# Joining the two recurrences of a decayed attention into one scan, and adding its residual on GpSimd

### What is the reference?

```
# first: the cumulative layer
qkv = rms(x) @ w_qkv.T;  q, k = rms(q), rms(k);  w = exp(k)
y = sigmoid(q) * cumsum(w * v) / (cumsum(w) + 1e-6)
u, g = split(y @ w_swiglu.T);  out = x + u * silu(g) @ w_out.T
x = layernorm(x + out)

# second: the decayed layer, k = x, v = ctx_2048, per channel, step by step over the tokens
no = max(o, u + k);        A = exp(o - no);       E = exp(u + k - no)
y  = (A * p + E * v) / (A * q + E)
no2 = max(w + o, k);       A2 = exp(w + o - no2); E2 = exp(k - no2)
p, q, o = A2 * p + E2 * v, A2 * q + E2, no2
x = layernorm(x + y)
```

### Which lines change?

The layout: the running maximum and `u + k` share one buffer, so do the numerator and the denominator, and the decay is written twice, for a scan of 520 elements that makes both at once. Three pairs of DVE operations on 256 elements become three operations on 512. The DVE scan now needs the products of POOL. POOL adds the turned `x` (the keys) to the turned y, and PE transposes the sum, with no residual matmul. The order: on ACT the exponentials of both layers stand one tick earlier; on DVE the joined scan stands first in its tick and the reciprocal of the decayed layer two ticks later; on POOL the sum stands ahead of the other pieces of its tick.

```diff
@@ -2058,7 +2058,7 @@
             "pe": [(at, self.gate_pe(c)) for c, at in gates] + [(0, self.turn_x_pe), (8, self.past_pe), (17, self.out_pe(0)), (2, self.project_pe),
                    (11, self.turn_y_pe), (19, self.out_pe(1))],
             "act": [(at, self.gate_act(c)) for c, at in gates] + [(11, self.turn_y_act), (0, self.turn_x_act), (21, self.scale_act), (2, self.square_act),
-                    (0, self.square_x_act), (6, self.exp_act)],
+                    (0, self.square_x_act), (5, self.exp_act)],
             "dve": [(at + 1, self.gate_dve(c)) for c, at in gates] + [(20, self.stats_dve), (7, self.weighted_dve), (9, self.den_dve), (10, self.y_dve)],
             "pool": [(3, self.scales_pool), (20, self.tail_shift_pool)],
             "sp": [],
@@ -2088,27 +2088,29 @@
         self.wseq, self.useq = wk("w_columns", [P, R, T1]), wk("u_columns", [P, R, SEQ])
         self.kb = [wk(f"keys{s}", [P, R, T1]) for s in (0, 1)]
         self.vb = [wk(f"values{s}", [P, R, SEQ]) for s in (0, 1)]
-        self.ob = wk("running_max", [P, R, T1])
-        self.uk, self.no = wk("u_plus_k", [P, R, SEQ]), wk("max_now", [P, R, SEQ])
+        self.ou = wk("running_max_and_u_plus_k", [P, 2, R, T1])
+        self.ob, self.uk = self.ou[:, 0], self.ou[:, 1, :, 0:SEQ]
+        self.no = wk("max_now", [P, R, SEQ])
         self.d2 = [wk(f"decay_arg{s}", [P, R, SEQ]) for s in (0, 1)]
         self.dd = [wk(f"exp_args{s}", [P, 2, R, SEQ]) for s in (0, 1)]
         self.k2 = [wk(f"key_arg{s}", [P, R, SEQ]) for s in (0, 1)]
-        self.a2, self.b2, self.ev2 = wk("decay", [P, R, T1]), wk("key_weight", [P, R, T1]), wk("weighted", [P, R, T1])
-        self.ae = wk("now_weights", [P, 2, R, SEQ])
-        self.pb, self.qb = wk("numerator", [P, R, T1]), wk("denominator", [P, R, T1])
-        self.ev, self.ap, self.aq = wk("e_v", [P, R, SEQ]), wk("a_p", [P, R, SEQ]), wk("a_q", [P, R, SEQ])
-        self.num, self.den, self.rden = wk("num", [P, R, SEQ]), wk("den", [P, R, SEQ]), wk("rden", [P, R, SEQ])
+        self.a2, self.eb = wk("decay_twice", [P, 2, R, T1]), wk("weighted_and_key_weight", [P, 2, R, T1])
+        self.ae = wk("decay_now_e_v_and_weight_now", [P, 3, R, SEQ])
+        self.pq = wk("numerator_and_denominator", [P, 2, R, T1])
+        self.apq, self.nd, self.rden = wk("decayed_now", [P, 2, R, SEQ]), wk("num_and_den", [P, 2, R, SEQ]), wk("rden", [P, R, SEQ])
         self.yT = [wk(f"yT{s}", [P, R, SEQ]) for s in (0, 1)]
+        self.sT = [wk(f"x_plus_yT{s}", [P, R, SEQ]) for s in (0, 1)]
         B = p.bank
         self.bT = self.bY = B[7]
         self.tail_from_bank()
         self.v_loaded = p.transfers("c_loaded", 1)
-        self.args = st("args", 7); self.exped = st("exped", 4); self.pv = st("weighted", 2)
-        self.ys = st("o_ready", 8)
-        self.zeroed = p.once("zeroed", 8); self.set_up = p.once("set_up", 4)
+        self.args = st("args", 6); self.exped = st("exped", 4); self.pv = st("weighted", 2)
+        self.ys = st("o_ready", 5)
+        self.sT_ready = st("y_summed")
+        self.zeroed = p.once("zeroed", 6); self.set_up = p.once("set_up", 4)
 
     def setup_pool(self, pool):
-        fill = [(t[:], self.NEG) for t in (self.wseq, *self.kb)] + [(t[:], 0.0) for t in (self.a2, self.b2, self.ev2, self.pb, self.qb)]
+        fill = [(t[:], self.NEG) for t in (self.wseq, *self.kb)] + [(t[:], 0.0) for t in (self.a2, self.eb, self.pq)]
         for t, value in fill:
             pool.memset(t, value).then_inc(self.zeroed.sem, 1)
 
@@ -2144,6 +2146,7 @@
         act.wait_ge(self.x_turned.sem, self.x_turned.all(t))
         if begun(t - 2):
             act.wait_ge(self.args.sem, self.args.all(t - 2))
+            act.wait_ge(self.sT_ready.sem, self.sT_ready.all(t - 2))
         self.nc.scalar.copy(self.kb[s][:, :, 1:], self.bT[:, 0:D].rearrange("p (r t) -> p r t", r=self.R)).then_inc(self.xT_ready.sem, 1)
 
 
@@ -2157,17 +2160,16 @@
             link = Links(dve.wait_ge, self.args, t)
             if part == 0:
                 dve.wait_ge(self.xT_ready.sem, self.xT_ready.all(t))
-                link(v.tensor_tensor_scan(flat(self.ob), flat(self.wseq), flat(self.kb[s]), self.NEG, ALU.add, ALU.max))
+                link(v.tensor_tensor_scan(self.ob.rearrange("p r t -> p (r t)"), flat(self.wseq), flat(self.kb[s]), self.NEG, ALU.add, ALU.max))
                 if begun(t - 2):
                     dve.wait_ge(self.exped.sem, self.exped.all(t - 2))
                 link(v.tensor_tensor(self.d2[s][:], prev, cur, ALU.subtract))
                 link(v.tensor_tensor(self.k2[s][:], k, cur, ALU.subtract))
-                link(v.tensor_tensor(self.uk[:], k, self.useq[:], ALU.add))
+                link(v.tensor_tensor(self.uk, k, self.useq[:], ALU.add))
             else:
                 link.k = 4
-                link(v.tensor_tensor(self.no[:], prev, self.uk[:], ALU.max))
-                link(v.tensor_tensor(self.dd[s][:, 0], prev, self.no[:], ALU.subtract))
-                link(v.tensor_tensor(self.dd[s][:, 1], self.uk[:], self.no[:], ALU.subtract))
+                link(v.tensor_tensor(self.no[:], prev, self.uk, ALU.max))
+                link(v.tensor_tensor(self.dd[s][:], self.ou[:, :, :, 0:SEQ], self.no[:].unsqueeze(1).to_broadcast([P, 2, self.R, SEQ]), ALU.subtract))
                 link.close()
         return go
 
@@ -2179,9 +2181,9 @@
             act.wait_ge(self.pv.sem, self.pv.all(t - 1))
         for h in range(DH):
             at = slice(2 * h, 2 * h + 2)
-            ac.activation(self.a2[:, at, 1:], self.d2[s][:, at, :], ACT.Exp, bias=self.w[:, h:h + 1]).then_inc(self.exped.sem, 1)
-        ac.activation(self.b2[:, :, 1:], self.k2[s][:], ACT.Exp).then_inc(self.exped.sem, 1)
-        ac.activation(self.ae[:], self.dd[s][:], ACT.Exp).then_inc(self.exped.sem, 1)
+            ac.activation(self.a2[:, :, at, 1:], self.d2[s][:, at, :].unsqueeze(1).to_broadcast([P, 2, 2, SEQ]), ACT.Exp, bias=self.w[:, h:h + 1]).then_inc(self.exped.sem, 1)
+        ac.activation(self.eb[:, 1, :, 1:], self.k2[s][:], ACT.Exp).then_inc(self.exped.sem, 1)
+        ac.activation(self.ae[:, 0:3:2], self.dd[s][:], ACT.Exp).then_inc(self.exped.sem, 1)
 
 
     def values_pool(self, pool, t, s):
@@ -2189,45 +2191,46 @@
         pool.wait_ge(self.v_loaded.sem(t), self.v_loaded.all(t))
         if begun(t - 1):
             pool.wait_ge(self.ys.sem, self.ys.all(t - 1))
-        pool.tensor_tensor(self.ev2[:, :, 1:], self.b2[:, :, 1:], self.vb[s][:], ALU.mult).then_inc(self.pv.sem, 1)
-        pool.tensor_tensor(self.ev[:], self.ae[:, 1], self.vb[s][:], ALU.mult).then_inc(self.pv.sem, 1)
+        pool.tensor_tensor(self.eb[:, 0, :, 1:], self.eb[:, 1, :, 1:], self.vb[s][:], ALU.mult).then_inc(self.pv.sem, 1)
+        pool.tensor_tensor(self.ae[:, 1], self.ae[:, 2], self.vb[s][:], ALU.mult).then_inc(self.pv.sem, 1)
 
     def y_dve(self, part):
         def go(dve, t, s):
             v = self.nc.vector
-            flat = lambda a: a[:].rearrange("p r t -> p (r t)")
             link = Links(dve.wait_ge, self.ys, t)
+            flat = lambda a: a[:].rearrange("p i r t -> p (i r t)")
+            both = lambda a: a.unsqueeze(1).to_broadcast([P, 2, *a.shape[1:]])
             if part == 0:
                 dve.wait_ge(self.exped.sem, self.exped.all(t))
-                link(v.tensor_tensor_scan(flat(self.qb), flat(self.a2), flat(self.b2), 0.0, ALU.mult, ALU.add))
-                link(v.tensor_tensor(self.aq[:], self.ae[:, 0], self.qb[:, :, 0:SEQ], ALU.mult))
-                link(v.tensor_tensor(self.den[:], self.aq[:], self.ae[:, 1], ALU.add))
+                dve.wait_ge(self.pv.sem, self.pv.all(t))
+                link(v.tensor_tensor_scan(flat(self.pq), flat(self.a2), flat(self.eb), 0.0, ALU.mult, ALU.add))
+                link(v.tensor_tensor(self.apq[:], both(self.ae[:, 0]), self.pq[:, :, :, 0:SEQ], ALU.mult))
+                link(v.tensor_tensor(self.nd[:], self.apq[:], self.ae[:, 1:3], ALU.add))
             elif part == 1:
                 link.k = 3
-                link(v.reciprocal(self.rden[:], self.den[:]))
+                link(v.reciprocal(self.rden[:], self.nd[:, 1]))
             else:
                 link.k = 4
-                dve.wait_ge(self.pv.sem, self.pv.all(t))
-                link(v.tensor_tensor_scan(flat(self.pb), flat(self.a2), flat(self.ev2), 0.0, ALU.mult, ALU.add))
-                link(v.tensor_tensor(self.ap[:], self.ae[:, 0], self.pb[:, :, 0:SEQ], ALU.mult))
-                link(v.tensor_tensor(self.num[:], self.ap[:], self.ev[:], ALU.add))
                 if begun(t - 2):
-                    dve.wait_ge(self.y_ready.sem, self.y_ready.all(t - 2))
-                link(v.tensor_tensor(self.yT[s][:], self.num[:], self.rden[:], ALU.mult))
+                    dve.wait_ge(self.sT_ready.sem, self.sT_ready.all(t - 2))
+                link(v.tensor_tensor(self.yT[s][:], self.nd[:, 0], self.rden[:], ALU.mult))
                 link.close()
         return go
 
 
```

(29 more changed lines are left out.)

### What did one profiled run look like?

One profiled execution on the slowest core, in us unless ns is written; L12 is line 12 of the kernel. 1 busy time (PEld: TensorE's weight loads), 2 busy tenths in 40 slices (PEclk: granted clock), 3 DMA queues, 4 the chain that ended last, 5 costly groups with the idle time before them and its releaser, 6 DMA issues.

```text
span 4613.1 us, 87910 instructions
## 1 busy us (share of the span) xinstructions
PE 4375.4 (95%) x32596; PEld 3081.7 (67%) x32643; DVE 3192.0 (69%) x5962; ACT 2112.9 (46%) x4518; POOL 1511.4 (33%) x3106
## 2 busy tenths in 40 slices
PE   8999998899989999897899999999998999999999
PEld 6776997455547777776466666666665666666666
DVE  5667337788878788888555555555555777676698
ACT  4556113355554443343455555555553444444465
POOL 1112004433312233332344444444442323333243
PEclk9999999899999999999899999999998999999999
DMA  1003003444411100000000000000001000000000
GB/s 47 2 24 99 1 1 74 103 91 92 91 41 36 62 22 9 8 8 8 33 1 1 1 1 1 1 1 1 1 1 61 8 11 8 10 8 8 2 18 19
DMA packets 118791, 117.09 MB, mean 25 GB/s; under 512 B 22688, under 2 KB 110560, under 8 KB 113248
## 3 DMA queue, kind: packets, MB, share of 16 engines
q1 hardware_dynamic: 116656, 108.45, 9.2%
q10 hardware_dynamic: 1712, 3.02, 0.2%
HBM read 93.85 MB, written 16.78 MB: 24 GB/s over the span
## 4 chain that ended last, share of the span: by engine, by line
PE 81%; DVE 12%; ACT 3%; issue 2%; POOL 1%; DMA 1%; SPq 0%; DVEq 0%; POOLq 0%; ACTq 0%
PE banks L2535 15%; PE banks L2932 6%; PE banks L1312 5%; PE banks L2785 5%; PE banks L3149 4%; PE banks L798 4%; PE banks L1480 3%; PE banks L1295 3%; PE banks L2003 3%; PE banks L1188 3%; PE banks L2601 2%; PE banks L827 2%; PE banks L3018 2%; PE banks L3118 1%; PE banks L2701 1%
## 5 line engine op out<-in xcount | busy, mean ns | idle before, releaser
L301 POOL TENSOR_TENSOR var_eps<-mean_var,ln_eps 128x1 f32<-128x1 f32 x384 | 76.3, 199 | 1050.7 <-DVE mean_var L297 915.5
L1352 ACT ACTIVATE exps<-banks 128x512 f32<-128x512 f32 x512 | 284.7, 595 | 216.6 <-PE banks L1295 216.5
L1200 DVE TENSOR_REDUCE neg_max<-banks 128x4 f32<-128x1024 f32 x256 | 309.4, 1210 | 84.2 <-PE banks L1188 84.0
L2589 DVE TENSOR_TENSOR q_normed<-banks,factors 128x512 f32<-128x512 f32 x256 | 176.4, 689 | 251.7 <-POOL factors L2579 251.7
L2556 ACT ACTIVATE squares<-banks 128x512 f32<-128x512 f32 x256 | 153.0, 597 | 394.9 <-PE banks L2535 394.9
L2003 PE MATMUL banks<-yT,w_swiglu 128*128 128x128 f32 x2048 | 250.5, 276 | 29.8 <-DVE hidden L2027 28.5
L2579 POOL TENSOR_TENSOR factors<-mean_squares,minus_half 128x4 f32<-128x4 f32 x256 | 258.4, 1010 | 21.5 <-POOL mean_squares L2575 0.3
L2003 PEld LDWEIGHTS banks<-yT,w_swiglu 128*128 128x128 f32 x2048 | 240.6, 192 | 36.1 <-issue 32.9
L2535 PE MATMUL banks<-wq,x_turned 128*128 128x512 f32 x512 | 249.1, 609 | 2.2 <-ACT x_turned L2515 1.9
L2932 PE MATMUL banks<-wq,xT 128*128 128x512 f32 x512 | 244.0, 599 | 1.8 <-DVE q_normed L2963 1.8
L2785 PE MATMUL banks<-w_proj,yT 128*128 128x256 f32 x1024 | 242.2, 380 | 3.2 <-ACT yT L2768 3.1
(11 more groups left out here) (381 smaller groups left out, 10970.3 us busy)
## 6 DMA issues: line engine op xcount, KB each, us to landing
contextT<-in_ctxT SPq DMA_DIRECT2D x96, 128.0 KB, 2.5
parts_context<-parts SPq DMA_DIRECT2D x96, 64.0 KB, 2.5
parts_x<-parts SPq DMA_DIRECT2D x96, 64.0 KB, 2.0
stack<-parts_context SPq DMA_DIRECT2D x32, 192.0 KB
stack<-parts_x SPq DMA_DIRECT2D x32, 192.0 KB
stack<-in_c_fill SPq DMA_DIRECT2D x8, 640.0 KB, 14.9
context<-in_ctx SPq DMA_DIRECT2D x64, 64.0 KB, 2.2
context<-in_ctx SPq DMA_DIRECT2D x32, 128.0 KB, 2.3
```

The costliest lines, as they stand in the source:

```text
L1200: v.tensor_reduce(self.mx[s][:, :, 2 * i:2 * i + 2].rearrange("p h g -> p g h"), self.bM[i % 2].rearrange("p g (h c) -> p g h c", h=DH), A ...
L1352: self.nc.scalar.activation(self.e[n % 8][:], self.bE[self.slot(t, n) % 2].rearrange("p (l c) -> p l c", l=DH), ACT.Exp, scale=self.TOK ** ...
```

### What were the times without the change?

| | |
|---|---|
| median of 3 runs | 4622.79 us (4619.88 to 4623.41) |
| the profiled execution | 4614.87 us, span 4613.1 us |
| granted TensorE clock, mean | 0.982 |
| PE busy | 4375.4 us (95%) |
| DVE busy | 3192.0 us (69%) |
| ACT busy | 2112.9 us (46%) |
| POOL busy | 1511.4 us (33%) |

### Did it help?

New time over old: 0.9939, so faster.

The kernel after takes 4592.7 us (median of 4 runs, 4592.28 to 4596.83), beside 4623.1 us for the kernel before on the same chip: ratio 0.9939, 95% interval 0.9926 to 0.9951, 30 us less.

What follows compares the result with a forecast made beforehand. DVE with its wait was taken to set the pace, PE close behind. The joined scan 0.26 us earlier and 0.7 us less to y made about 1.0 us per tile, 30 us over some 30 tiles: 4593 us, range 4574 to 4614.

Steps and rivals of the forecast that it cites:

- ACT's order: On ACT in the woven layers: decayed exponentials earlier, so the weighted values come about 0.5 us sooner per tile.
- What bounds the kernel: Woven-layer tile of 17.94 us: DVE, with its 1.43 us wait for weighted values, sets the pace; PE is close behind.
- PE's wait for y: In each woven-layer tile before the change, PE stands 0.43 us for y.
- DVE's shorter work: On DVE: three joined pairs save about 0.2 us each, the scan of 520 about 0.1: 0.7 us per tile.
- the stretch from the start of the joined scan to the end of y: On DVE: loses a 1.79 us reciprocal, gains 1.1 us of wider scan and operations: 0.7 us less.
- POOL's chain: On POOL: sum (about 0.69 us), scales, tails, products run as one chain; the joined scan starts only 0.26 us earlier.
- moving the residual from PE to POOL: PE loses the residual matmul and two transposition passes, about 0.65 us; POOL adds the residual in about 0.69 us.
- The sum: Whole kernel: about 1.0 us saved per tile over some 30 steady tiles, 30 us, giving 4593 us.

### Why the total was right and its cause was not

**The main cause.** The kernel became 30 us faster because ACT does the exponentials of both layers one tick earlier, so that DVE no longer stands 1.43 us per tile before the weighted product (the cumulative layer's values times their exponential), for which ACT gave the exponential late. With ACT's order alone in the old kernel it took 4587.9 us against 4618.8 (ratio 0.9928, 0.9913 to 0.9943), 17.11 us per tile. With everything of the change except ACT's order it took 4632.0 us (ratio 1.0025, 1.0016 to 1.0034), 18.50 us per tile. The whole change gives 17.30, the old kernel 17.94. So on top of ACT's order the joined operations, the moved reciprocal and the sum on POOL cost 0.19 us per tile, and without it 0.56. In whole times ACT's order alone (0.9928) and the whole change (0.9939) have overlapping intervals; the 0.19 us is the steady difference of tile periods in the traces.

**What bounds the kernel.** The prediction said that DVE with its wait for ACT sets the pace, with PE close behind. That was right: without the wait a tile falls by 0.83 us and not by 1.43, and then PE, busy 16.40 of 17.11 us, has a single gap of 0.71 us. The prediction counted PE's wait for y, 0.43 us, and not the larger one, 1.06 us for DVE's gated product.

**ACT's order.** The prediction named it, as the weighted values 0.5 us sooner. Measured from the end of y, the weighted product starts 9.81 us later in the old kernel, 9.26 in the new one and 9.03 with ACT's order alone: 0.55 us sooner in the whole change, so the size was right there. But this term was booked behind DVE's shorter work and then half cancelled against POOL, so that only 0.26 us of it stood in the sum, where alone it is worth 0.83 us per tile, more than the whole change.

**DVE's shorter work.** The prediction reckoned that joining takes 0.7 us of work per tile from DVE, and that the stretch from the start of the joined scan to the end of y gets 0.7 us shorter, since a reciprocal leaves it. The stretch did: it takes 6.97 instead of 7.74 us. The durations hold too (512 elements 0.69 us, the scan of 520 1.24 us for two of 0.70 to 0.76). But DVE's busy time fell by 0.27 us per tile and not by 0.7. With the residual on PE instead of POOL it fell by 0.50 (15.18 against 15.68), so 0.23 us of it are lost where POOL's sum and DVE meet. The step that failed is the one from there to the gain: against ACT's order alone, joining, reordering and sum together win nothing. The shorter stretch is in the main work moved and not saved: the reciprocal of 1.75 us now stands behind y, in place of the numerator's scan, product and addition, and the decayed y starts 1.82 us after the end of y instead of 1.69. In the new layout the joining itself is worth something: with the joined operations split again the kernel took 4610.1 us, 17.76 us per tile, 0.46 us more.

**POOL's chain.** The prediction named it, put the joined scan 0.26 us earlier after y than the old scan, and gave the sum 0.69 us. The scan came 0.12 us later (10.33 us after the end of y, 10.21 before), which is 0.38 us off: the sum took 1.13 us, 0.44 more than reckoned, and DVE waits 0.58 us for POOL's second product. The scales, which began 0.74 us after y in the old kernel, begin 3.43 us after it; but not all of that is the sum's, as the squares that they need end only 2.41 us after y in the new kernel. With the residual back on PE and no sum on POOL the wait is gone and a tile takes 17.11 us (4582.6 us, ratio 0.9915), although PE is busy 16.31 us of it instead of 15.78. So moving the residual from PE to POOL relieved an engine that did not bind and loaded one that then did.

**The sum.** Forecast were 1.0 us per tile over 30 tiles; measured 0.64 us: 0.77 us less from the scan to y, and 0.12 us more from y to the scan. Over 30 tiles that would be 19 us. The total of 4593 us was met (4592.7) by luck, because the gain outside the undisturbed tiles was left out: 8.8 us in five tiles in or right behind which DVE works for the following layer and 3.4 us while the pipeline fills, beside 14.9 us in 23 undisturbed tiles. Two errors cancelled.

**Which exponential counts.** Moving only the decayed layer's exponentials in the old kernel gave 4597.2 us and 17.34 us per tile. Moving only the cumulative layer's gave 4637.9 us and 18.65: it puts the decayed exponentials and the decayed scaling later, on which DVE's scan (1.50 us) and PE's transposition (1.03 us) then wait, so nothing is gained; and it brings POOL's products beside DVE's scan, which makes DVE busy 0.65 us longer, and that is nearly all of the 0.71 us lost. The pair gives 17.11.

### What carries over to other kernels?

When a change joins operations, moves work between engines and also shifts entries in a list, price the shift first: an entry that waits on an in-order engine holds everything behind it, and here two shifted entries were worth more than the rest together. Move work to another engine only after you have read when that engine's next dependent piece is due; POOL was 33% busy over the program, and still its few pieces formed the one chain that the joined scan waited for. Look also at what the moved piece will run beside: its length on paper (0.69 us) was not its length there (1.13 us). A right total is no proof of its terms: run the cheapest part of the change alone.

### What did the runs show of the hardware?

The sum on POOL took 1.13 us at the median and 0.68 us at the least, while POOL's products of the same size took 0.69 and 0.73 us. It starts 0.05 us after a DVE scan with both inputs in SBUF, and ends 0.48 us after that scan; the DVE subtraction that follows takes 0.72 us instead of 0.42. With only the cumulative exponentials moved, the product on POOL met the DVE scan in the same way and took 1.13 us, and the DVE product behind the scan 0.72 us. The products that took 0.69 us ran beside DVE operations with one input in a PSUM bank, and the one sum that took 0.68 us, that of the last tile, ran beside a DVE reduction with one input in SBUF. The Trainium skill, page "SBUF — State Buffer", section "Who interferes with whom", says that a DVE instruction with two SBUF inputs contends with a GpSimd instruction that reads SBUF, and that the lock on what they share is exclusive. The trace agrees that they contend; as the sum ends 0.48 us after the scan, and takes 0.68 us where it meets none, about 0.2 us of it were not held up.

In the kernel with ACT's old order and the rest of the change, PE stood 1.95 us for DVE in one tile, and its granted clock in that tile was 0.91 on average, so a part of the tile passed at 1.2 GHz instead of 2.4; the 16 matmuls behind the wait took 2.61 us instead of 2.02. In the tile behind it PE stood 1.19 us and the clock was 1.00. Both tiles took 18.50 us, so the lower clock did not lengthen the tile: PE was not what it waited for. In the old kernel PE stood 1.06 us there and the clock was 1.00, and with the joined operations split it stood 1.28 us at 1.00.
